# Attention walk of a graph network: both branches of the leaky ReLU carried beside the rows and in the node table

## What was changed

The projection stage also computes 0.2 times the source logits of each block on ScalarE, and a third store puts them behind each row in HBM, so that a row has 264 values. The walk gathers the longer rows. Ahead of the walk VectorE makes the node table from the node's logit less its maximum, and from 0.2 times the logit less its maximum. A step then adds both source branches to both node branches in one addition of twice the columns, and takes the larger of the two; the subtraction of the maximum is gone from the step, and the signal `z_ready` comes with the maximum of the branches.

```diff
 # projection, sync engine
-                sp.dma_start(rows[:, ds(b * BT, BT), :], a.sums[:, ds(b * BT, BT), :]).then_inc(stored, 16)
+                sp.dma_start(rows[:, ds(b * BT, BT), 0:W1H], a.sums[:, ds(b * BT, BT), :]).then_inc(stored, 16)
+                sp.wait_ge(slope_ready, b + 1)
                 with nc.allow_non_contiguous_dma(reason="the heads' logits of each node"):
+                    sp.dma_start(rows[:, ds(b * BT, BT), W1H:W2H], sloped[:, ds(b * BT, BT), :]).then_inc(stored, 16)
                     sp.dma_start(logits[:, ds(b * BT, BT), :], a.sums[:, ds(b * BT, BT), D:W1H]).then_inc(stored, 16)
 # projection, ScalarE, at the end of a block
+                act.wait_ge(h_copied, (b + 1) * NPAIR)
+                act.activation(sloped[:, ds(b * BT, BT), :], a.sums[:, ds(b * BT, BT), D:W1H], ACT.Copy, scale=SLOPE
+                               ).then_inc(slope_ready, 1)
 # walk, GpSimd and ScalarE
-            gather_rows(pool, picks, a.projected_dram.ap(), rows, W1H, rows_in, gathers_begun, freed)
+            gather_rows(pool, picks, a.projected_dram.ap(), rows, W2H, rows_in, gathers_begun, freed)
...
-                act.activation(source[:, u % 2, :, :], rows[:, ds(place, 1), :, D:W1H].rearrange("p o g h -> p (o g) h"),
+                act.activation(source[:, u % 2, :, :], rows[:, ds(place, 1), :, D:W2H].rearrange("p o g h -> p (o g) h"),
                                ACT.Copy).then_inc(source_brought, 1)
 # walk, VectorE
             def add_source(s, u, ring):
                 dve.wait_ge(logit_ready, s + 1)
                 dve.wait_ge(source_brought, s + 1)
-                dve.tensor_tensor(z[:, u % 2, :, :], source[:, u % 2, :, :], ps_logit[u % 2][:, :, 0:H], ALU.add
-                                  ).then_inc(source_added, 1)
+                dve.tensor_tensor(branches[:, u % 2, :, :, :].rearrange("p g k h -> p g (k h)"), source[:, u % 2, :, :],
+                                  ps_logit[u % 2][:, :, :], ALU.add).then_inc(source_added, 1)
 
             def bend(s, u, ring):
                 dve.wait_ge(source_added, s + 1)
-                zz = z[:, u % 2, :, :]
-                dve.scalar_tensor_tensor(out=zz, in0=zz, scalar=SLOPE, in1=zz, op0=ALU.mult, op1=ALU.max
-                                         ).then_inc(bent, 1)
-
-            def subtract_maximum(s, u, ring):
-                dve.wait_ge(bent, s + 1)
-                zz = z[:, u % 2, :, :]
-                dve.tensor_tensor(zz, zz, ps_logit[u % 2][:, :, H:2 * H], ALU.subtract).then_inc(z_ready, 1)
+                dve.tensor_tensor(z[:, u % 2, :, :], branches[:, u % 2, :, 0, :], branches[:, u % 2, :, 1, :], ALU.max
+                                  ).then_inc(z_ready, 1)
...
-            dve.tensor_copy(table[:, :, 0, :], a.attention[:, :, :]).then_inc(table_ready, 1)
+            of_node, top = a.attention[:, :, 0:H], a.attention[:, :, H:2 * H]
+            dve.tensor_tensor(differences[:, :, 0:H], of_node, top, ALU.subtract).then_inc(differences_ready, 1)
+            dve.scalar_tensor_tensor(out=differences[:, :, H:2 * H], in0=of_node, scalar=SLOPE, in1=top, op0=ALU.mult,
+                                     op1=ALU.subtract).then_inc(differences_ready, 1)
+            dve.wait_ge(differences_ready, 2)
+            dve.tensor_copy(table[:, :, 0, :], differences[:, :, :]).then_inc(table_ready, 1)
...
-            steps(dve, (0, 6, 3, 6, 3, 4, 3),
-                  (one_hot, find_tile, add_source, add, bend, weigh, subtract_maximum))
+            steps(dve, (0, 6, 3, 6, 3, 4), (one_hot, find_tile, add_source, add, bend, weigh))
```

More of the change, by code:

```diff
@@ L40 @@
 W1H = D + H
+W2H = D + 2 * H
 E0, R0 = 6, 128
@@ L69, in __init__ @@
         self.normed_dram = nc.dram_tensor("normed", [NP, D], F32)
-        self.projected_dram = nc.dram_tensor("projected", [NP, W1H], F32)
+        self.projected_dram = nc.dram_tensor("projected", [NP, W2H], F32)
         self.logit_dram = nc.dram_tensor("source_logit", [NP, H], F32)
@@ L1741, in project @@
         f_lo = st.sbuf("f_lo", [P, 2, 2, KD, P], F32R)
+        sloped = st.sbuf("sloped", [P, NT, H])
         turn = [st.psum(f"turn{i}", [P, 2, KD, P]) for i in range(2)]
@@ L1748, in project @@
             st.sem(n) for n in ("normed_ready", "turned", "hi_ready", "f_ready", "h_ready", "h_copied"))
-        spare_cleared, stored = st.sem("spare_cleared"), st.sem("stored")
+        spare_cleared, stored, slope_ready = st.sem("spare_cleared"), st.sem("stored"), st.sem("slope_ready")
         block = st.stack.enter_context(nc.Block())
@@ L1766, in store @@
                 sp.wait_ge(h_copied, b * NPAIR + NPAIR)
-                sp.dma_start(rows[:, ds(b * BT, BT), :], a.sums[:, ds(b * BT, BT), :]).then_inc(stored, 16)
+                sp.dma_start(rows[:, ds(b * BT, BT), 0:W1H], a.sums[:, ds(b * BT, BT), :]).then_inc(stored, 16)
+                sp.wait_ge(slope_ready, b + 1)
                 with nc.allow_non_contiguous_dma(reason="the heads' logits of each node"):
+                    sp.dma_start(rows[:, ds(b * BT, BT), W1H:W2H], sloped[:, ds(b * BT, BT), :]).then_inc(stored, 16)
                     sp.dma_start(logits[:, ds(b * BT, BT), :], a.sums[:, ds(b * BT, BT), D:W1H]).then_inc(stored, 16)
             blocks(sp, store)
-            sp.wait_ge(stored, 16 * 2 * NB)
+            sp.wait_ge(stored, 16 * 3 * NB)
         @block.gpsimd
@@ L2202, in attend @@
         tables = WalkTables(st, a, weights=False)
-        rows = st.sbuf("rows", [P, RING, GE, W1H])
+        rows = st.sbuf("rows", [P, RING, GE, W2H])
         weighted = st.sbuf("weighted", [P, WRING, GE, W1H])
@@ L2210, in attend @@
         table = st.sbuf("table", [P, NT + 1, 2, 2 * H], mybir.dt.float32r)
-        source = st.sbuf("source", [P, 2, GE, H])
+        source = st.sbuf("source", [P, 2, GE, 2 * H])
         warm = st.sbuf("warm", [P, 2 * D], mybir.dt.float32r)
         ps_warm = st.psum("ps_warm", [P, 2 * D])
+        branches = st.sbuf("branches", [P, 2, GE, 2, H])
+        differences = st.sbuf("differences", [P, NT + 1, 2 * H])
         z = st.sbuf("z", [P, 2, GE, H])
@@ L2220, in attend @@
         gathers_begun, table_ready, hot_ready, turned, turned_copied, logit_ready, \
-            source_added, bent, z_ready, p_ready, rows_weighted, landed, freed, source_brought, \
+            source_added, differences_ready, z_ready, p_ready, rows_weighted, landed, freed, source_brought, \
             product_ready, added = (st.sem(n) for n in (
                 "gathers_begun", "table_ready", "hot_ready", "turned", "turned_copied", "logit_ready",
-                "source_added", "bent",
+                "source_added", "differences_ready",
                 "z_ready", "p_ready", "rows_weighted", "landed", "freed", "source_brought",
@@ L2346, in _ @@
             dve.tensor_copy(warm[:, :], a.columns[:, 0:1].to_broadcast([P, 2 * D])).then_inc(table_ready, 1)
-            dve.tensor_copy(table[:, :, 0, :], a.attention[:, :, :]).then_inc(table_ready, 1)
+            of_node, top = a.attention[:, :, 0:H], a.attention[:, :, H:2 * H]
[4 more added lines that the diff above has]
+            dve.tensor_copy(table[:, :, 0, :], differences[:, :, :]).then_inc(table_ready, 1)
             dve.wait_ge(table_ready, 3)
-            dve.tensor_tensor(table[:, :, 1, :], a.attention[:, :, :], table[:, :, 0, :].bitcast(F32), ALU.subtract
+            dve.tensor_tensor(table[:, :, 1, :], differences[:, :, :], table[:, :, 0, :].bitcast(F32), ALU.subtract
                               ).then_inc(table_ready, 1)
             dve.wait_ge(tables.loaded, tables.count)
-            steps(dve, (0, 6, 3, 6, 3, 4, 3),
-                  (one_hot, find_tile, add_source, add, bend, weigh, subtract_maximum))
+            steps(dve, (0, 6, 3, 6, 3, 4), (one_hot, find_tile, add_source, add, bend, weigh))
         @block.tensor
```

## What the kernel has to compute

```python
h = (x @ W).reshape(N, H, C)
a_src = jnp.einsum('nhc,hc->nh', h, att_src)
a_dst = jnp.einsum('nhc,hc->nh', h, att_dst)
e = jax.nn.leaky_relu(a_src[src] + a_dst[dst], negative_slope=0.2)
m = jax.ops.segment_max(e, dst, num_segments=N)
p = jnp.exp(e - m[dst])
denom = jax.ops.segment_sum(p, dst, num_segments=N)
alpha = p / (denom[dst] + 1e-16)
out = jax.ops.segment_sum(alpha[:, :, None] * h[src], dst, num_segments=N)
```

## Baseline

| what | value |
|---|---|
| time, median of 3 runs | 4213.88 us (4210.85 to 4218.25) |
| profiled execution: its own time | 4212.84 us |
| its span | 4211.1 us |
| first gather of the walk to its last addition | 2584.6 to 3660.1 us |
| GpSimd, gathers of the walk, x782 | 779.1 us busy, mean 996 ns, 304.3 us idle before them |
| TensorE in 3000 to 3300 us | 277.44 us busy, granted clock 1.00 |
| VectorE in 3000 to 3300 us | 219.80 us busy |
| ScalarE in 3000 to 3300 us | 88.20 us busy |

### Its profile

One profiled execution on the slowest core, in us unless ns is written; L12 is line 12 of the kernel. 1 busy time (PEld: TensorE's weight loads), 2 busy tenths in 40 slices (PEclk: granted clock), 3 DMA queues, 4 the chain that ended last, 5 costly groups with the idle time before them and its releaser, 6 DMA issues. The chain is left out here.

```text
span 4211.1 us, 89695 instructions
## 1 busy us (share of the span) xinstructions
PE 3097.8 (74%) x17107; PEld 2437.4 (58%) x17108; DVE 2577.0 (61%) x7656; ACT 1401.1 (33%) x3503; POOL 2394.1 (57%) x2405
## 2 busy tenths in 40 slices
PE   2667666777799975499458943999999999754882
PEld 1334444444577754499447843777777777543882
DVE  5333333333688887455567853777777777785555
ACT  1333333333455543366330001222222222221661
POOL 3777777777344535433207735777777777435441
PEclk6777777777899986699778975999999999955996
DMA  5333333333100003333425621333333333223446
GB/s 189 105 105 105 105 105 105 104 104 104 54 14 14 15 25 107 110 97 98 152 78 157 169 88 48 98 99 100 98 98 99 99 99 99 64 80 120 119 125 215
DMA packets 279155, 417.78 MB, mean 99 GB/s; under 512 B 93612, under 2 KB 193829, under 8 KB 278826
## 3 DMA queue, kind: packets, MB, share of 16 engines
q0 software_dynamic: 102240, 262.44, 21.8%
q1 hardware_dynamic: 154810, 114.43, 9.7%
q10 hardware_dynamic: 22032, 40.12, 3.0%
HBM read 335.07 MB, written 81.39 MB: 99 GB/s over the span
## 5 line engine op out<-in xcount | busy, mean ns | idle before, releaser
L463 POOL DMA_INDIRECT att_rows<-projected,att_picked x782 | 779.1, 996 | 304.3 <-issue 215.7
L568 PE MATMUL agg_part<-agg_rows,agg_hot 128*128 x1760 | 686.2, 532 | 318.0 <-ACT agg_rows L518 147.3
L463 POOL DMA_INDIRECT agg_rows<-normed,agg_picked x782 | 746.3, 954 | 282.7 <-issue 214.7
L568 PEld LDWEIGHTS agg_part<-agg_rows,agg_hot 128*128 128x128 f32 x1760 | 405.3, 255 | 598.4 <-issue 546.5
L518 ACT ACTIVATE agg_rows<-agg_rows,agg_group_weight 128x256 f32<-128x256 f32 x782 | 354.9, 501 | 668.7 <-DMA agg_rows<-normed,agg_picked 668.7
L540 DVE TENSOR_TENSOR sums<-sums,agg_part 128x257 f32 x440 | 186.7, 424 | 631.6 <-PE agg_part L568 630.1
L2381 PE MATMUL att_part<-att_weighted,att_hot 128*128 128x260 f32 x1760 | 495.6, 405 | 0.0
L1501 POOL DMA_INDIRECT results<-mix_experts_result,mix_experts_result_id x220 | 213.6, 971 | 373.8 <-DVE mix_experts_result L1593 340.0
L2329 DVE TENSOR_TENSOR att_weighted<-att_rows,att_weighted 128x512 f32<-128x512 f32 x440 | 307.7, 699 | 176.1 <-issue 176.1
L2364 PEld LDWEIGHTS att_ps_logit<-att_table,att_hot_turned 128*128 128x128 f32 x1760 | 242.3, 192 | 253.1 <-issue 251.7
L2385 PE MATMUL att_ps_warm<-att_warm,att_ident 128*128 128x512 f32 x880 | 365.9, 497 | 0.0
(11 more groups left out here) (369 smaller groups left out, 6435.0 us busy)
## 6 DMA issues: line engine op xcount, KB each, us to landing
maxima_spread<-look ACTq DMA_DIRECT2D x153, 256.0 KB
mix_experts_rows<-slots SPq DMA_DIRECT2D x110, 258.0 KB
mix_sum_got<-results SPq DMA_DIRECT2D x28, 896.0 KB
agg_rows<-normed,agg_picked POOLq DMA_INDIRECT x782
att_rows<-projected,att_picked POOLq DMA_INDIRECT x782
projected<-attention_sums SPq DMA_DIRECT2D x7, 910.0 KB
nodes<-x SPq DMA_DIRECT2D x7, 896.0 KB, 12.5
normed<-nodes SPq DMA_DIRECT2D x7, 896.0 KB, 5.6
```

The source lines that it names most:

```text
L463: pool.indirect_dma_start(rows[:, half * U + u, g, 0:width], None, source, bass.IndirectOffsetOnAxis(picks.picked[:, at, u * GE + g:u * GE ...
L568: last_mm = pe.matmul(part[u % 2][:, :], hot[:, u % HOT, g, :], rows[:, ds(place, 1), g, :].rearrange("p o d -> p (o d)"), start=(g == 0), ...
```

## On the chip

The kernel needs nearly the same time, 0.39% less.

The changed kernel takes 4197.81 us (median of 6 runs, 4195.93 to 4201.45) against 4215.16 us before: ratio 0.9961, interval 0.9951 to 0.9971. It is faster by 17 us, not by the 47 us forecast. Its profiled execution took 4198.09 us with a span of 4196.3 us.

What follows compares the result with a forecast made beforehand. A two-step ring through VectorE's late signal bound the walk at 2.40 us a step; GpSimd's gathers would bind next at 2.28. 0.12 us x 440 steps = 53 us, less 6 us for projection: 4167 us, range 4150 to 4194.

Steps and rivals of the forecast that it cites:

- the ring: In the attention walk, VectorE's last subtraction to the second one after: 4.73 us, 2.37 us a step; shrinks to about 3.57 us.
- the forecast's strongest rival: Gathers already set the walk's pace, longer rows stretch them some 10 us, projection loses 6 us: 4230 us; slower given 0.03.
- the operation removed: VectorE's subtraction in each walk step: VectorE itself gains little without it, since these tiny operations overlap their neighbours.
- TensorE's own time: In the walk, TensorE without its 67.9 us wait for z: (900 - 67.9)/375 = 2.22 us a step.
- GpSimd's own time: In the walk, gathers with their issue gaps bind next: 2.26 us a step, taken as 2.28 with jitter; 53 us gained.
- slack: GpSimd's wait for free rows in the walk, 53.5 us in the stretch; scaled to 440 steps it caps the gain at 63 us.
- the forecast's own sum: GpSimd's gathers plus issue gaps in the walk's stretch: (663.2 + 184.9)/375 = 2.26 us a step.
- rows 1.5% longer: Longer rows gathered in the walk hardly matter if GpSimd's issue sets the rate.
- the projection: Seven projection blocks each get a third store, 0.40 us to issue, and a small ScalarE operation with its wait: 6 us lost.
- twice the columns: In the walk's addition and source copy, twice the columns cost some ten ns each, off the path.

## Review

### Why the prediction was right in its mechanism and wrong in its size

The forecast was a gain of 47 us, to 4167 us; the kernel took 4197.81 us against 4215.16. The main cause: the change freed the walk from the ring that had paced it, but GpSimd's gathers stood close behind, and they became slower as well. Their busy time rose from 779.1 to 805.8 us, because those that began inside a VectorE operation with two large SBUF inputs were held until its end, for longer than before. With the one-hot operation alone reading one of its inputs from PSUM, same work, the gathers were busy for 783.8 us, the walk took 1032.9 us instead of 1053.9, and the kernel 4171.74 us.

- **Right: what paced the walk before.** The forecast said that VectorE's late subtraction, which signals to TensorE that the logits z are ready, TensorE's logit matmuls and ScalarE's copies form a ring of 4.73 us over two steps, 2.37 us a step where a step took 2.40. With half of the gathers left out of the old kernel its walk stayed at 1074.2 us (1075.5 with all), so GpSimd did not pace it; the forecast's strongest rival, gathers that already set the pace, falls with that. With half of them left out of the changed kernel the walk took 986.3 us, and a single wait that puts this signal back to its old moment, just behind the weighing of the rows, made it 1058.2 us.
- **Right: the operation removed is worth little in itself.** That wait accounts for 71.9 of the 87.9 us between old and changed walk with half of the gathers; 16.0 us are left for all else, the lighter VectorE among it.
- **Right: TensorE's own time.** It was put at 2.22 us a step; with half of the gathers left out of the changed kernel a step took 2.20 us, and TensorE waited 4.7 us in 800 ahead of its logit matmuls.
- **Wrong: GpSimd's own time, put at 2.26 us a step and a gain of 53 us in the walk; it came to 2.37 us a step** (1030 ns and a gap of 0.305 us for each of 782 gathers, in 440 steps). Two terms were mis-sized. The first is the gap between gathers. This is GpSimd in the list of waits of the kernel before, 2700 to 3600 us (us in total, times, longest):

```profile
POOL att_rows L463 <- issue: 184.9, 577, 2.0
...
POOL att_rows L463 <- SPq L2262: 53.5, 90, 1.6
```

The 53.5 us shown as waiting for freed rows were taken as slack in full and the 184.9 us as all the gaps. But the ordinary gap of 0.305 us stands ahead of every gather: 90 of them, 27 us, were among the 53.5 us, and 577 of them make only 176 of the 184.9 us. With 0.305 us for each of the 667 gathers the forecast's own sum gives 2.31 us a step. In the changed kernel, where no gap is over 0.32 us, they add up to 238.0 us; before, they were 278.7 us, so the slack was 40.7 us in the whole walk and not 63. The second is the gather itself, held at 994 ns in the sum; its mean went from 996 to 1030 over the whole walk, and 26.7 us more were busy; that VectorE can hold a gather had no place in the forecast. What is left is 40.7 - 26.7 = 14.0 us, and with 7.6 us from a shorter end of the walk (17.7 us from the last gather's end before, 10.1 after) 21.6 us, which is what the walk gained.

- **Right: rows 1.5% longer hardly matter.** With the longer rows and the projection's store put into the old kernel alone, the mean gather was 1002 ns, the walk 1075.0 us and the program 4217.65 us.
- **Right in size: the projection.** Put at 6 us, it lost 4.6 us.
- **Right in size: twice the columns.** Put at some ten ns each, they cost 8 ns: in 2700 to 3600 us the addition went from 163 to 171 ns and the copy of the source from 208 to 216 ns.

On the lock between the two engines the Trainium skill, SBUF — State Buffer, section "Who interferes with whom", says: "A DVE instruction with two SBUF inputs contends with a GpSimd instruction that reads SBUF". A gather reads its row numbers from SBUF (`att_picked`), and the traces agree: 165 gathers that began inside or just ahead of the one-hot with two SBUF inputs lost 22.6 us in all, 143 that met it so with one input in PSUM lost 0.4 us. The same section tells of a probe in which `tensor_tensor` did not stall a DMA; for these gathers the measurement decides, as both operations that held them are `tensor_tensor`.

Still open: why the gathers fell later in the one-hot and the weighing before than after. Of the gathers in 2600 to 3640 us that met the two operations (307 before, 325 after), 244 lost time before and 265 after. On average 0.197 us of the one-hot were left when such a gather began before, 0.292 us after; of the weighing 0.390 and 0.453 us. That freed rows are signalled just after the weighing, which would time a waiting gather well, fits this, and none of the 49 gathers that waited for longer than the ordinary gap was held; but it was not tried. Nor was the weighing freed of its second SBUF input, so that its part (41.9 us in the changed kernel) is read from the trace and not from a run.

### What to carry to other kernels

Before a gain is sized by the next limit, take from that limit's waits the gap that it always has: here each gap of 0.305 us between gathers counted as waiting when a semaphore happened to end it. In a software pipeline, where an operation's signal stands in its engine's list can be worth far more than the operation's time: z from before the weighing was worth 71.9 us where other limits were lifted. And if GpSimd's gathers become the pace, look at which VectorE operations they start in; moving one input of such an operation to PSUM took 21.0 us off the walk here.

### What the runs showed of the hardware that was not expected

A gather that begins inside a VectorE operation with two large SBUF inputs is held until that operation ends: 1.19 us instead of 0.95 when it began 0.05 us into the 0.42 us one-hot, 1.35 us when it began 0.16 us into the 0.69 us weighing. It loses what is left of the operation less 0.13 us (read from all 250 gathers of the changed kernel that began at least 0.05 us into one, with at least 0.14 us of it left), and one that began just ahead of the weighing lost nothing (33 gathers). An input in PSUM takes the hold away (88 gathers, none held) and costs VectorE nothing (mean 417 against 421 ns). With one wait set a turn too late, the walk took 2233.6 us. TensorE stood idle for 656.7 us ahead of its logit matmuls there, and its granted clock was 0.60 on average in 3500 to 4500 us, between its two levels (1.2 and 2.4 GHz), against 1.00 in the walks of the other kernels; the logit matmuls took 326 ns against 247.
